# First attention: probabilities made by query rows and transposed, in place of scores made twice

## The diff under test

The scores are made once per head, with queries on the partitions and two passes (K1 and K2 against Q1). VectorE takes the negated maximum of each query block, ScalarE takes the exponentials with the maximum as bias and collects the sums of each row, four activations per head. VectorE inverts the sums, GpSimd multiplies the rows with them in place (four instructions), and TensorE transposes the ten 128x128 blocks of the result into PSUM. VectorE copies the blocks of the first 128 keys to `probs`, ScalarE the rest. The second scores, the turned maxima, Q2, the added blocks, the matmul with ones and the logarithm are gone. The loop over batches is unrolled into one pass over all 128 heads; Q and K are projected 3 heads ahead (2 before), and the projections of V of the next batch and of the output of the last one are spread over steps of the running batch. The output is projected in two halves through one PSUM bank. In step n TensorE issues: the transposes of head n, the scores of head n + 1, on some steps the first half of the output projection, the projection of Q of head n + 3, the product with V of an earlier pair, the projection of K of head n + 3, and the rest. There are two buffers of `row_probs` and one region of PSUM for the scores. The scale 1/8 moves into the weights of Q. In the diff most of what goes is cut, since it stands in the functions above.

```diff
-        ROWS, COLS, MISC, OUT = 0, 1536, 3072, 3584
+        ROWS, TURNED, MISC, OUT = 0, 1536, 3072, 3584
+        PROBS_AT = (0, 128, 384, 768)
...
+            def add_bias(i):
+                pool.wait_ge(xn_ready, i + 1)
                 for t in range(TT):
                     xt = rows_of(X, i, t)
                     pool.tensor_tensor(xt, xt, bo[:, :], ALU.add).then_inc(bias_added, 1)
-                for h in range(H):
-                    add_probs(i, h)
-                    if has_next and h == 5:
-                        root(i, 1)
-            pipeline(pool, B, body)
+            def scale_probs(n):
+                pool.wait_ge(inv_ready, n + 1)
+                for qt in range(TT):
+                    part = row_probs[:, n % 2, PROBS_AT[qt]:PROBS_AT[qt] + (qt + 1) * P]
+                    pool.tensor_scalar(part, part, sums_inv[:, n % 2, qt:qt + 1], None, ALU.mult).then_inc(scaled, 1)
+            root(0)
+            pool.wait_ge(wts_ld, 16 * 8)
+            add_bias(0)
+            for n, i, h in steps(-1):
+                if is_head(n + 1):
+                    scale_probs(n + 1)
+                if n >= 0 and i + 1 < B:
+                    if h == 2:
+                        root(i + 1)
+                    if h == 8:
+                        add_bias(i + 1)
...
+            def take_v(i, u):
+                dve.wait_ge(v_psum, 8 * i + u + 1)
+                if i >= 2:
+                    dve.wait_ge(z_psum, NPAIR * (i - 1))
+                at = TURNED + 512 * (u % 2) if i == 0 else OUT
+                dve.tensor_copy(V[:, i % 2, u // 2, 512:1024], ps[:, at:at + 512]).then_inc(v_odd, 1)
+            def row_max(n):
+                if n >= 2:
+                    dve.wait_ge(exp_ready, TT * (n - 1))
+                for k, blocks in enumerate(ROW_SETS):
+                    dve.wait_ge(rows_psum, len(ROW_SETS) * n + k + 1)
+                    for qt in blocks:
+                        at = ROWS + ROWS_AT[qt]
+                        ins = dve.tensor_reduce(minus_max[:, n % 2, qt:qt + 1], ps[:, at:at + (qt + 1) * P], AX, ALU.max,
+                                                negate=True)
+                    ins.then_inc(max_ready, 1)
+            def take_turned(n):
+                dve.wait_ge(turned_0, n + 1)
+                if n >= SLOTS:
+                    dve.wait_ge(z_psum, (n - SLOTS) // 2 + 1)
+                dve.tensor_copy(probs[:, n % SLOTS, 0:S], ps[:, TURNED:TURNED + S]).then_inc(taken_0, 1)
+            def invert_sums(n):
+                dve.wait_ge(exp_ready, TT * (n + 1))
+                if n >= 2:
+                    dve.wait_ge(scaled, TT * (n - 1))
+                dve.reciprocal(sums_inv[:, n % 2, :], sums[:, n % 2, :]).then_inc(inv_ready, 1)
+            def q_part(m):
+                dve.wait_ge(q_hi, m + 1)
+                lo = Q1[DH0:P, m % SLOTS, :]
+                dve.scalar_tensor_tensor(out=lo, in0=ps[DH0:P, MISC:MISC + S], scalar=bq[DH0:P, m % H:m % H + 1],
                                          in1=lo.bitcast(F32), op0=ALU.add, op1=ALU.subtract).then_inc(q_lo, 1)
...
+            def k_part(m):
+                dve.wait_ge(k_hi, m + 1)
+                if m >= SLOTS:
+                    dve.wait_ge(rows_psum, len(ROW_SETS) * (m - SLOTS + 1))
+                dve.scalar_tensor_tensor(out=K2[0:DH0, m % SLOTS, :], in0=ps[0:DH0, MISC:MISC + S],
+                                         scalar=bk[0:DH0, m % H:m % H + 1], in1=K1[0:DH0, m % SLOTS, :].bitcast(F32),
                                          op0=ALU.add, op1=ALU.subtract).then_inc(k_lo, 1)
...
+            def add_out(i, half):
+                dve.wait_ge(out_psum, 2 * i + half + 1)
+                dve.wait_ge(bias_added, TT * (i + 1))
+                xb = rows_of(X, i, 2 * half, 2)
+                dve.tensor_tensor(xb, xb, ps[:, OUT:OUT + 512], ALU.add).then_inc(x_done, 1)
+            dve.wait_ge(tables_ready, 3)
+            for u in (1, 3, 5, 7):
+                take_v(0, u)
+            for n, i, h in steps(-LEAD):
+                if is_head(n + 1):
+                    row_max(n + 1)
+                if is_head(n):
+                    take_turned(n)
+                if is_head(n + 1):
+                    invert_sums(n + 1)
+                if h == 1 and n >= H:
+                    add_out(i - 1, 0)
+                if is_head(n + LEAD):
+                    q_part(n + LEAD)
+                    k_part(n + LEAD)
+                if h == 1 and n >= H:
+                    add_out(i - 1, 1)
+                if n >= 0 and i + 1 < B:
+                    if h < len(stages_of_batch):
+                        stages_of_batch[h](i + 1)
+                    if h in (9, 11, 13, 15):
+                        take_v(i + 1, h - 8)
...
+            def exponent(n):
+                if n >= 2:
+                    act.wait_ge(turned_123, n - 1)
+                for k, blocks in enumerate(ROW_SETS):
+                    act.wait_ge(max_ready, len(ROW_SETS) * n + k + 1)
+                    for qt in blocks:
+                        at, to, w = ROWS + ROWS_AT[qt], PROBS_AT[qt], (qt + 1) * P
+                        act.activation(row_probs[:, n % 2, to:to + w], ps[:, at:at + w], ACT.Exp,
+                                       bias=minus_max[:, n % 2, qt:qt + 1],
+                                       accum_out=sums[:, n % 2, qt:qt + 1]).then_inc(exp_ready, 1)
+            def q_part(m):
+                act.wait_ge(q_psum, m + 1)
+                if m >= SLOTS:
+                    act.wait_ge(rows_psum, len(ROW_SETS) * (m - SLOTS + 1))
+                act.activation(Q1[:, m % SLOTS, :], ps[:, MISC:MISC + S], ACT.Identity, bias=bq[:, m % H:m % H + 1]
                                ).then_inc(q_hi, 1)
-            def k_part(i, h):
-                act.wait_ge(k_psum, nth(i, k_psum, h + 1))
-                act.wait_ge(k_lo, nth(i, k_lo, h - SLOTS + 1))
-                act.activation(K1[:, h % SLOTS, :], misc(), ACT.Identity, bias=bk[:, h % H:h % H + 1]
+            def k_part(m):
+                act.wait_ge(k_psum, m + 1)
+                if m >= SLOTS:
+                    act.wait_ge(k_lo, m - SLOTS + 1)
+                act.activation(K1[:, m % SLOTS, :], ps[:, MISC:MISC + S], ACT.Identity, bias=bk[:, m % H:m % H + 1]
                                ).then_inc(k_hi, 1)
...
+            def take_turned(n):
+                act.wait_ge(turned_123, n + 1)
+                if n >= SLOTS:
+                    act.wait_ge(z_psum, (n - SLOTS) // 2 + 1)
+                act.activation(probs[:, n % SLOTS, S:CAUSAL], ps[:, TURNED + S:TURNED + CAUSAL], ACT.Copy
+                               ).then_inc(taken_123, 1)
+            def take_z(p):
+                act.wait_ge(z_psum, p + 1)
+                if p >= NPAIR:
+                    act.wait_ge(out_psum, 2 * (p // NPAIR))
+                act.activation(zT[:, p % NPAIR, :], ps[:, OUT:OUT + S], ACT.Identity,
+                               bias=bv[:, p % NPAIR:p % NPAIR + 1]).then_inc(z_ready, 1)
+            copy_x(0)
+            copy_ctx(0)
+            for u in (0, 2, 4, 6):
+                take_v(0, u)
+            for n, i, h in steps(-LEAD):
+                if is_head(n + 1):
+                    exponent(n + 1)
+                if is_head(n + LEAD):
+                    q_part(n + LEAD)
+                if is_head(n):
+                    take_turned(n)
+                if pair_of(n) is not None:
+                    take_z(pair_of(n))
+                if n >= 0 and i + 1 < B:
+                    if h == 5:
+                        copy_x(i + 1)
+                    if h == 7:
+                        copy_ctx(i + 1)
+                    if h in (9, 11, 13, 15):
+                        take_v(i + 1, h - 9)
+                if is_head(n + LEAD):
+                    k_part(n + LEAD)
...
+            def score_rows(n):
+                pe.wait_ge(q_lo, n + 1)
+                pe.wait_ge(k_lo, n + 1)
+                s, read = n % SLOTS, 0
+                for blocks in ROW_SETS:
+                    read += len(blocks)
+                    if n:
+                        pe.wait_ge(exp_ready, TT * (n - 1) + read)
+                    for qt in blocks:
                         at, w = ROWS + ROWS_AT[qt], (qt + 1) * P
                         made = max(w, 2 * P)
-                        pe.matmul(ps[:, at:at + made], Q1[:, s, qt * P:(qt + 1) * P], K1[:, s, 0:made],
-                                  start=True, stop=False)
+                        for keys, first in ((K1, True), (K2, False)):
+                            pe.matmul(ps[:, at:at + made], Q1[:, s, qt * P:(qt + 1) * P], keys[:, s, 0:made],
+                                      start=first, stop=False)
                         mm = pe.matmul(ps[:, at + w - P:at + w], identr[:, :], mask_qk[:, :], start=False, stop=True)
...
+                    mm.then_inc(rows_psum, 1)
+            def turn_probs(n):
+                pe.wait_ge(scaled, TT * (n + 1))
```

(227 more changed lines are left out.)

310 lines of the change are left out of this document (21 added, 289 removed).

## The computation

```python
q = jnp.einsum('bpm,hmd->bphd', fp8_round(query_input), fp8_round(W_Q)) + b_Q
k = jnp.einsum('bpm,hmd->bphd', fp8_round(key_input), fp8_round(W_K)) + b_K
v = jnp.einsum('bpm,hmd->bphd', fp8_round(value_input), fp8_round(W_V)) + b_V
scores = jnp.einsum('bqhd,bkhd->bhqk', q, k) / attn_scale      # attn_scale = 8
scores = jnp.where(causal[None, None], scores, jnp.float32(IGNORE))
pattern = jax.nn.softmax(scores, axis=-1)
z = jnp.einsum('bkhd,bhqk->bqhd', v, pattern)
out = jnp.einsum('bqhd,hdm->bqm', z, W_O) + b_O
```

## Baseline

| what | value |
|---|---|
| median of 3 runs | 2948.32 us (2947.13 to 2953.08) |
| profiled execution, its span | 2949.12 us, 2947.5 us |
| granted TensorE clock, mean of the execution | 0.938 |
| busy share of the span: PE, DVE, ACT, POOL | 85%, 63%, 51%, 28% |
| line 567, ACT, exponentials, 128x1280, one per head, mean | 1231 ns |
| line 575, ACT, 128x512, mean | 633 ns |
| line 315, POOL, tensor_scalar of 128x4, mean | 231 ns |

### Profiler output for the unedited kernel

One profiled execution on the slowest core, in us unless ns is written; L12 is line 12 of the kernel. 1 busy time (PEld: TensorE's weight loads), 2 busy tenths in 40 slices (PEclk: granted clock), 3 DMA queues, 4 the chain that ended last, 5 costly groups with the idle time before them and its releaser, 6 DMA issues. The chain is left out here.

```text
span 2947.5 us, 48555 instructions
## 1 busy us (share of the span) xinstructions
PE 2503.3 (85%) x16613; PEld 1614.4 (55%) x16613; DVE 1853.9 (63%) x3128; ACT 1492.3 (51%) x2079; POOL 834.5 (28%) x1005
## 2 busy tenths in 40 slices
PE   1899998999989967658999985769999759999998
PEld 0566665666656644423333332335555448888887
DVE  6656556565565538638888864657777446666664
ACT  2646455464554613225777761127666444444443
POOL 2323233232332311111111111111333423444543
PEclk9999999999999977777999996879999869999999
DMA  4000000000000038424333301232222153455542
GB/s 102 15 1 14 0 14 14 0 14 0 7 0 0 1 86 247 156 104 135 109 93 100 109 25 61 70 95 70 77 68 73 32 144 121 150 147 145 142 150 60
DMA packets 178473, 217.59 MB, mean 74 GB/s; under 512 B 45295, under 2 KB 123376, under 8 KB 178320
## 3 DMA queue, kind: packets, MB, share of 16 engines
q1 hardware_dynamic: 162560, 181.16, 20.6%
q0 software_dynamic: 15760, 34.40, 4.8%
HBM read 156.68 MB, written 64.55 MB: 75 GB/s over the span
## 5 line engine op out<-in xcount | busy, mean ns | idle before, releaser
L1088 DVE TENSOR_REDUCE l_maxes<-l_ps 128x2 fp32r<-128x1024 f32 x256 | 311.3, 1222 | 64.8 <-PE l_ps L966 61.5
L328 POOL TENSOR_TENSOR l_added_probs<-l_probs 128x384 f32<-128x384 f32 x128 | 133.3, 1042 | 622.2 <-ACT l_probs L567 622.2
L1141 ACT ACTIVATE l_probs<-l_ps 128x1024 f32<-128x1024 f32 x256 | 258.0, 1022 | 92.2 <-PE l_ps L1005 91.9
L460 DVE TENSOR_REDUCE l_maxes<-l_ps 128x1 fp32r<-128x128 f32 (+3 forms) x512 | 215.0, 482 | 80.2 <-PE l_ps L675 77.3
L1088 DVE TENSOR_REDUCE sa_maxes<-sa_ps 128x2 fp32r<-128x1024 f32 (+3 forms) x256 | 204.1, 821 | 80.4 <-PE sa_ps L974 80.3
L697 PE MATMUL l_ps<-l_Q,l_K 128*128 128x256 f32 (+2 forms) x512 | 204.7, 400 | 8.8 <-DVE l_V L468 6.3
L438 DVE SCALAR_TENSOR_TENSOR l_K<-l_ps,l_bk,l_K 64x512 fp32r<-64x512 f32 x128 | 95.1, 743 | 184.7 <-ACT l_K L541 184.7
L1141 ACT ACTIVATE sa_probs<-sa_ps 128x1024 f32<-128x1024 f32 (+1 forms) x192 | 165.8, 878 | 82.8 <-PE sa_ps L1014 82.8
L567 ACT ACTIVATE l_probs<-l_ps 128x1280 f32<-128x1280 f32 x128 | 157.6, 1231 | 72.7 <-PE l_ps L699 72.7
L560 ACT ACTIVATE l_Q<-l_ps 1x512 fp32r<-1x512 f32 x128 | 74.8, 584 | 204.1 <-PE l_ps L682 204.1
L698 PE MATMUL l_ps<-l_Q,l_K 128*128 128x256 f32 (+2 forms) x512 | 167.6, 327 | 0.0
(11 more groups left out here) (376 smaller groups left out, 6357.6 us busy)
## 6 DMA issues: line engine op xcount, KB each, us to landing
ex_raw<-in_L_ffn_w_dram SPq DMA_DIRECT2D x171, 256.0 KB, 3.6
l_QS<-l_q SPq DMA_DIRECT2D x192, 64.0 KB, 2.2
l_KS<-l_k SPq DMA_DIRECT2D x192, 64.0 KB, 2.2
sa_QS<-sa_q SPq DMA_DIRECT2D x192, 64.0 KB, 2.2
l_v<-kv_V SPq DMA_DIRECT2D x8, 1024.0 KB, 4.3
l_V<-l_v SPq DMA_DIRECT2D x32, 256.0 KB, 2.6
sa_KS<-sa_k SPq DMA_DIRECT2D x192, 32.0 KB, 1.9
X<-in_x_dram SPq DMA_DIRECT2D x8, 512.0 KB, 3.9
```

The source lines that it names most:

```text
L328: pool.tensor_tensor(added, probs[:, s, P:S], probs[:, s, COLS_AT[1]:COLS_AT[1] + S - P], ALU.add).then_inc(add_steps, 1)
L460: ins = dve.tensor_reduce(maxes[:, h % 2, qt:qt + 1], ps[:, at:at + (qt + 1) * P], AX, ALU.max)
L1088: dve.tensor_reduce(self.maxes[:, n % 3, slot:slot + HALF + 1:HALF], ps[:, to:to + 2 * BANK].rearrange("p (e m) -> p e m", e=2)[:, :, off: ...
L1141: act.activation(self.probs[:, n % 4, :, to:to + w], ps[:, at:at + 2 * BANK].rearrange("p (e m) -> p e m", e=2)[:, :, 0:w], ACT.Exp, scale ...
```

## Forecast, written ahead of the run

One head's closed serial chain was taken to bound the first attention: 128 x 10.5 + 8 x 10 = 1424 us, plus 70 us for the clock, 1494 - 965 = 529 us longer; predicted 3480 us, range 3340 to 3640.

## Measured

Run time went up by 18.5%.

| | before | after |
|---|---|---|
| time, median | 2948.16 us (2947.13 to 2953.08, 4 runs) | 3494.62 us (3491.44 to 3496.49, 4 runs) |
| profiled execution, its span | 2949.12 us, 2947.5 us | 3491.44 us, 3489.7 us |
| granted TensorE clock, mean | 0.938 | 0.855 |
| last addition of the first attention ends at | 1059 us | 1606 us |

The ratio is 1.1849, with a 95% interval of 1.1828 to 1.1869: 546 us slower. The first attention ends 547 us later, so all of the difference lies in it.

The account below looks back on a forecast made before the run.

Parts of the forecast that it names:

- the exchange of work: First attention, TensorE: single-pass scores, turned maxima and sums go, ten transposes come at 1.6 us per head; nearly even.
- the sum: First attention: 128 heads at 10.5 us plus 8 batches at 10 us, 1424 us, before 70 us for the clock.
- The chain: First attention, per head: transposes, scores, maxima, exponential, reciprocal and GpSimd's four multiplications run serially, 10.5 us.
- the third term: Between scores and GpSimd: maxima end 1.1 us behind, exponential 0.9 us, reciprocal 0.4 us, besides hand-overs of 0.3 us.
- GpSimd's rate: GpSimd's four multiplications per head: about 2.7 ns a column, 4.4 us for 1280 columns.
- The clock: First attention: TensorE busy about 60%, so a lower granted clock slows transposes and scores, 70 us added.
- The output projection: First attention: 14.6 us per batch doesn't fit whole into the wait for GpSimd and adds about 10 us per batch.
- the 965 us: First attention before the change: 965 us for 128 heads, subtracted from 1494 us to give 529 us longer.

## Looking back

### Why the prediction was right on the whole, and where its terms were off

**The main cause.** The kernel is 546 us slower because of the order in which TensorE issues its work: the transposes of head n, which wait for GpSimd, stand ahead of the scores of head n + 1. Only new scores let VectorE, ScalarE and then GpSimd go on, so one head's chain must close before the next begins: 11.2 us per head in place of 6.0 us, each the median of 127 steps (in the kernel before, from one exponential of 1280 columns to the next). Shown by the swap: with the scores issued first, and the work the same, the kernel took 2997.33 us in place of 3494.62 us, 497 of the 546 us. Shown also from the other side, by one run each: with GpSimd's multiplications cut to one column the time fell by 468 us with the transposes first, and by 7 us with the scores first.

**That the exchange of work is nearly even for TensorE: only roughly.** It was forecast that the work that goes (the single-pass scores, the turned maxima, the sums) is worth about what the ten transposes cost. TensorE's busy time up to the end of the first attention, in the kernel before and in the changed kernel with the scores first, both near the full clock:

```profile
0.00:1060.00 1060.00, 917.68 (x5888) 614.95 (x5888) 609.13 (x1100) 556.19 (x783) 332.50 (x461) 1.00 0.05 13
...
0.00:1112.00 1112.00, 838.17 (x5120) 603.65 (x5120) 642.36 (x1262) 609.43 (x1527) 617.81 (x588) 0.96 0.05 12
```

So the exchange takes some 80 us, or 9%, off TensorE. It bought nothing, since TensorE no longer set the pace, and no term of the sum hung on it.

**The chain, forecast at 10.5 us per head at the full clock: too long by 1.0 us.** The changed kernel with 18 unused matmuls added per head in TensorE's wait for GpSimd has steps at the full clock. In one of them it is 9.5 us from the first transpose to the end of GpSimd's multiplications, and the shortest of its steps take 9.53 us. The terms, forecast and measured: transposes 1.6 and 1.07 us (the tail of the last one overlaps the scores); scores 1.8 and 1.93 us; from their end to GpSimd's start 2.7 and 2.24 us; GpSimd 4.4 and 4.26 us. In the third term the maxima were taken to end 1.1 us behind the scores, and end 0.75 us behind them in the kernel after. (In two successive heads of the kernel before, at 600 and 606 us, they end 1.1 and 2.1 us behind their scores; the smaller was taken.) GpSimd's rate, read off a multiplication of the same form in a later stage (926 ns for 128x256), was the term that mattered and was met: 925 ns in the kernel after. The page GPSIMD Engine Reference of the Trainium skill, section Engine selection, has one-input operations on this engine at roughly line rate. The traces do not agree: from 606 ns for 128 columns to 1706 ns for 512 it is 2.9 ns per column, while VectorE copies 512 columns out of PSUM in 680 ns, 1.3 ns per column. The measurement decides.

**The clock, forecast at 70 us: too small by half or more.** The step that failed is the price: a stretch elsewhere, with a granted clock of 0.78 at 59% busy, was turned into 70 us with no measured duration behind it. The clock itself came as read (0.79), but what runs slowly sits on the chain: ten transposes take 2.39 us where they take 1.31 us at the full clock, and the scores follow at half the clock for a part of their length. With 18 unused matmuls per head in TensorE's wait the clock was 0.93 and the kernel took 3341.27 us, so the clock costs at least 153 us. An estimate from the steps gives more: 11.2 us against 9.5 us at the full clock, on the 120 steps without the output projection, is some 200 us. The low clock follows from the order and is no second cause beside it: in the kernel with the scores first it is 0.96. The page TensorE: Matmul & The Clock Gate of the Trainium skill, section What's actually happening, says that the clock is set by how busy the array has been recently. The traces agree at the ends, with 0.99 at 92% busy before and 0.79 at 68% after, but a mean busy share does not give the clock: with the scores first it was 0.96 at 79%, and with GpSimd's work cut to one column as well 0.93 at 81%.

**The output projection, forecast at 10 us per batch: held.** The seven steps that have it take 19.6 to 20.8 us, against 11.2 us.

**The sum.** 3480 us was forecast and 3494.62 us measured. The chain was 128 x 1.0 = 128 us too dear and the clock at least 83 us too cheap, by the estimate some 130 us. A third error is small: the 965 us taken for the first attention before are the window from 100 to 1065 us, but its exponentials start at 78.66 us and its last addition ends at 1059 us, 980 us, so the difference came out some 15 us too large.

```profile
78.66 1.24 ACT L567 ACTIVATE l_probs<-l_ps 128x1280 f32<-128x1280 f32 x1 [3.98 <-PE l_ps L699]
```

The mechanism was right; that the total came within 15 us is in good part luck, since the errors cancel.

**What stays open.** With the scores first the kernel is still 49 us slower than the one before. This is the net of two differences. Its median step takes 6.9 us against 6.0 us before, and the 120 steps within the batches take 138 us more together. But the steps in which a batch is changed take about 19.9 us against 32.0 us, as the projections of V are spread and only those of the output stand together, which brings back some 85 us. In 100 to 1000 us of that kernel the projection of K waits 110.4 us for the low half of Q, which VectorE makes behind the reciprocal. Whether that wait makes the longer step was not tried.

### What to carry to other kernels

On an engine that works in the order of issue, and both starts a chain and takes its result, first issue the work that starts the next turn, then what waits for the last; the second buffer for the rows between them, which this kernel had, is of use only then. Otherwise the links add up, although no engine looks full. A term of the chain is to be priced at the clock that TensorE will have in that chain: ten transposes took 2.39 us at a granted clock of 0.50 behind a wait of 2.6 us, and 1.31 us where TensorE waited less and kept the full clock. To find whether an engine is a link, cut its work in both orders of issue: GpSimd's was worth 468 us in one and 7 us in the other.

### What the runs showed of the hardware

Adding matmuls made a kernel faster: 18 per head, never read, took 153 us off by way of the clock (0.93 in place of 0.79).

GpSimd's four multiplications take about 4.3 us in most steps and 5.3 us in two or three steps of each batch but the last, with the same shapes. In the kernel after, GpSimd and VectorE in such a step:

```profile
895.51 5.33 POOL L317 TENSOR_SCALAR l_row_probs<-l_row_probs,l_sums_inv 128x128 f32<-128x128 f32 x4 [6.90 <-DVE l_sums_inv L430]
```
```profile
898.66 0.70 DVE L388 CAST l_xn<-l_xn 128x1024 fp8e4<-128x1024 f32 x1
899.39 0.98 DVE L392 CAST l_xnb<-l_xn 128x1024 bf16<-128x1024 fp8e4 x1
```

VectorE's conversions of 1024 columns to fp8 and bf16 stand in these steps. The one from fp8 to bf16, 694 ns in the kernel before, takes 980 ns here; the one to fp8 takes 700 ns against 675 ns. The page GPSIMD Engine Reference of the Trainium skill, section Specifications, says that the two engines share their way to SBUF and contend in some modes of VectorE; GpSimd and VectorE got slower together here, which agrees. It is 1 us in each of these steps, and no run tried it by itself, so the cause is not shown.
